# The add of a rotary embedding moved from VectorE to GpSimd, and row statistics taken one block later, in a fused attention and feed-forward kernel

## The diff under test

The add T1 + T2 into QR moves from VectorE to GpSimd (`rotated`), for all 256 blocks. VectorE takes the statistics of block m-1 behind the products of block m, and those of block 15 at "stats". GpSimd adds block a-1 at the second quarter of block a's projection, and block 15 at "stats"; in the prologue it adds 15 blocks in a row, with the load of head 1's weights put behind block 7. Waits are added: the products wait for the add of two blocks before (T1 and T2 have two buffers), and GpSimd's add waits until the head before's QR block has been normalized.

```diff
             def rope(h, m):
                 n, b = h * 16 + m, m % 2
                 w.wait_ge(pq, n + 1)
+                w.wait_ge(qr, n - 1)
                 v.tensor_tensor(T1[b][:], PQ[b][:, 0:256],
...
-                w.wait_ge(t1s, n + 1)
-                w.wait_ge(t2s, n + 1)
-                v.tensor_tensor(QR[:, m * 256:(m + 1) * 256], T1[b][:], T2[b][:],
-                                AOT.add).then_inc(qr, 1)
-                w.wait_ge(qr, n + 1)
+                if m > 0:
+                    row_stats(h, m - 1)
+
+            def row_stats(h, m):
+                w.wait_ge(qr, h * 16 + m + 1)
                 w.wait_ge(hst, 7 * h)
                 for k in range(2):
                     col = 2 * m + k
...
                 elif kind == "stats":
-
-
+                    row_stats(h, MC - 1)
                     w.wait_ge(qst, 32 * (h + 1))
...
-            w.wait_ge(lnc, 11)
-            wload(1)
+
+            def rotated(h, m):
+                n, b = h * 16 + m, m % 2
+                w.wait_ge(t1s, n + 1)
+                w.wait_ge(t2s, n + 1)
+                w.wait_ge(qn, 32 * (h - 1) + 2 * (m + 1))
+                g.tensor_tensor(QR[:, m * 256:(m + 1) * 256], T1[b][:], T2[b][:],
+                                AOT.add).then_inc(qr, 1)
+
+            for m in range(MC - 1):
+                rotated(0, m)
+                if m == 7:
+                    w.wait_ge(lnc, 11)
+                    wload(1)
             for kind, h, a, b in steps():
-                if kind == "wload":
+                if kind == "qkv" and b == 1 and a > 0:
+                    rotated(h, a - 1)
+                elif kind == "stats":
+                    rotated(h, MC - 1)
+                elif kind == "wload":
                     wload(h)
```

## What the kernel has to compute

```python
def apply_rope(x, cos, sin):
    x1, x2 = jnp.split(x, 2, axis=-1)
    return jnp.concatenate([x1 * c - x2 * s, x1 * s + x2 * c], axis=-1)
...
proj = layernorm(x) @ w_qkv                 # x: (2048, 2048), 16 heads of 128
q, k, v = jnp.split(proj, 3, axis=-1)
q, k = apply_rope(q, cos, sin), apply_rope(k, cos, sin)
q, k = layernorm(q, scale, bias), layernorm(k, scale, bias)   # over the 128 of a head
a = tril(einsum('bhnd,bhmd->bhnm', q, k) ** 4)
out = einsum('bhnm,bhmd->bhnd', a / sum(a), v) @ w_out
x = x + layernorm(out)
x = x + layernorm(einsum('bsi,oi->bso', layernorm(x), binarize(weight)) + bias)
```

## The kernel as it stood

| | |
|---|---|
| time, median of 3 runs | 1547.81 us (1547.13 to 1548.67) |
| span of the profiled execution, slowest core | 1546.0 us (cores 1538.2 to 1546.0) |
| TensorE busy, 0 to 1546 us | 1412.0 us (91%) |
| VectorE busy | 1157.2 us (75%) |
| ScalarE busy | 793.8 us (51%) |
| GpSimd busy | 205.5 us (13%) |
| stretch of 150 to 950 us: TensorE, VectorE, ScalarE, GpSimd busy | 766.0, 629.0, 575.1, 141.7 us |
| mean granted TensorE clock, all cores | 0.978 to 0.984 |

### Its profile

One profiled execution on the slowest core, in us unless ns is written; L12 is line 12 of the kernel. 1 busy time (PEld: TensorE's weight loads), 2 busy tenths in 40 slices (PEclk: granted clock), 3 DMA queues, 4 the chain that ended last, 5 costly groups with the idle time before them and its releaser, 6 DMA issues.

```text
span 1546.0 us, 31352 instructions; the slowest of 8 cores (1538.2 to 1546.0 us)
## 1 busy us (share of the span) xinstructions
PE 1412.0 (91%) x9256; PEld 812.0 (53%) x9256; DVE 1157.2 (75%) x3052; ACT 793.8 (51%) x1642; POOL 205.5 (13%) x374
## 2 busy tenths in 40 slices
PE   3668999999999999999999999967899999999996
PEld 1445556666656566566566666534344444444442
DVE  4868878778778778777787787775477777777777
ACT  3771667767776777777677677777000100101101
POOL 1000121212212202112112112121100000000000
PEclk9999999999999999999999999968999999999998
DMA  9544424624625535345337246954844334233222
GB/s 253 198 96 75 83 57 61 117 43 75 106 47 83 88 58 90 70 73 93 62 57 117 49 70 105 156 96 107 245 116 140 95 112 134 95 137 96 96 55 82
DMA packets 181732, 154.13 MB, mean 100 GB/s; under 512 B 164384, under 2 KB 164384, under 8 KB 173376
## 3 DMA queue, kind: packets, MB, share of 16 engines
q0 software_dynamic: 15840, 89.73, 26.3%
q1 hardware_dynamic: 165728, 62.40, 18.7%
HBM read 132.19 MB, written 29.36 MB: 104 GB/s over the span
## 4 chain that ended last, share of the span: by engine, by line
PE 68%; DVE 13%; issue 8%; ACT 5%; DMA 3%; SPq 1%; POOL 0%; DVEq 0%; ACTq 0%; POOLq 0%
PE P L394 32%; PE P L486 14%; PE P L500 12%; PE P L428 5%; PE P L445 5%; ACT XB L783 2%; DVE T L531 2%; DMA QN<-xb 2%; DVE QN L614 1%; DVE T L534 1%; ACT LNXT L753 1%; DVE XB L654 1%; DVE QR L541 1%; DVE QST L548 1%; DVE XB L657 1%
## 5 line engine op out<-in xcount | busy, mean ns | idle before, releaser
L394 PE MATMUL P<-WH,LNXT 128*128 128x384 bf16 x4096 | 763.7, 328 | 54.4 <-ACT LNXT L753 25.7
L394 PEld LDWEIGHTS P<-WH,LNXT 128*128 128x128 bf16 x4096 | 396.5, 98 | 323.3 <-issue 74.7
L783 ACT ACTIVATE XB<-P 128x512 bf16<-128x512 f32 (+3 forms) x640 | 331.0, 522 | 16.1 <-PE P L428 12.6
L788 ACT ACTIVATE S4B<-XB 128x512 bf16<-128x512 bf16 (+3 forms) x379 | 219.5, 579 | 54.6 <-ACT XB L783 2.1
L428 PE MATMUL P<-QFM,KFM 128*128 128x512 bf16 (+3 forms) x640 | 226.3, 360 | 4.7 <-ACT XB L783 3.6
L486 PE MATMUL P<-LNXT,WH 128*128 128x512 bf16 x1024 | 226.1, 382 | 3.2 <-DMA WH<-attn_sc 3.2
L500 PE MATMUL P<-SW,L2F 128*128 128x512 fp8e4 x1024 | 223.3, 379 | 0.0
L531 DVE TENSOR_TENSOR T<-P,CS 128x256 f32<-128x256 f32 x256 | 107.5, 420 | 115.3 <-PE P L394 114.0
L834 POOL TENSOR_TENSOR S4B<-S4B,TRI 128x128 bf16<-128x128 bf16 x160 | 80.8, 506 | 691.0 <-ACT S4B L788 688.8
L486 PEld LDWEIGHTS P<-LNXT,WH 128*128 128x128 bf16 x1024 | 100.7, 98 | 126.1 <-issue 7.1
L500 PEld LDWEIGHTS P<-SW,L2F 128*128 128x128 bf16 x1024 | 100.3, 98 | 120.7
(11 more groups left out here) (100 smaller groups left out, 1078.6 us busy)
## 6 DMA issues: line engine op xcount, KB each, us to landing
WH<-wqkv POOLq DMA_DIRECT2D x16, 1536.0 KB, 15.7
X<-xb POOLq DMA_DIRECT2D x9, 1024.0 KB, 5.1
out<-X POOLq DMA_DIRECT2D x9, 1024.0 KB, 4.5
XB<-fwt POOLq DMA_DIRECT2D x16, 512.0 KB, 9.0
LNXT<-wout POOLq DMA_DIRECT2D x16, 512.0 KB, 12.6
attn_sc<-AFM SPq DMA_DIRECT2D x15, 512.0 KB, 5.0
XB<-xb SPq DMA_DIRECT2D x7, 1024.0 KB, 5.5
WH<-attn_sc POOLq DMA_DIRECT2D x13, 512.0 KB, 5.7
```

What stands on the lines that cost most here:

```text
L394: mm = t.matmul(PQ[m % 2][:, 0:384], LNXT[:, m * E + kc * 128:m * E + (kc + 1) * 128], WH[par][:, kc * 384:(kc + 1) * 384], start=(kc == 0 ...
L783: s.activation(S2B[u % 4][:, 0:nj], PS[u % 4][:, 0:nj], ACTF.Square).then_inc(s2, 1)
L788: s.activation(S4B[u % 8][:, 0:nj], S2B[u % 4][:, 0:nj], ACTF.Square).then_inc(s4, 1)
```

## On the chip

About level: a run takes 0.29% less time than it did.

The changed kernel takes 0.9971 of the time before (95% interval 0.9958 to 0.9985): 4.5 us less, with an interval of 2.3 to 6.5 us; the medians are 1548.2 and 1544.4 us. The profiled execution has a span of 1544.4 us on its slowest core; the mean span of the eight cores went from 1542.2 to 1539.0 us.

The account below looks back on a forecast made before the run. TensorE was taken to bound the rounds (766 of 800 us busy), VectorE counting only where its lateness reaches TensorE. 1547.8 - 6 won + 3 given back = 1544.8 us, rounded to 1544.5, range 1537 to 1553 us.

Parts of the forecast that it names:

- Most of the work taken off VectorE is slack: All blocks: the add occupied VectorE 0.53 us per block, 136 us over 256 blocks, nearly all of it slack.
- The prologue gains nothing: Prologue: ScalarE waits for TensorE's transposes and TensorE for ScalarE, a loop without VectorE's add, so nothing is won.
- a third of the bound, 6 us: Rounds: TensorE's 32 waits for the copy of v shrink by at most 0.53 us each, 17 us; a third counted.
- far case: GpSimd and VectorE slow each other on SBUF, masks and block 15's statistics come late: 0.8 us per head, near 1556 us.
- Each head's start gives back 0.2 us: Head starts: block 15's statistics (0.49 us) stand on VectorE ahead of the factors, costing 3 us over 15 heads.
- The adds delay masks at the heads' ends: Heads' ends, part of the slower case: GpSimd's adds delay masks by up to 1 us.

## Looking back

### Why the prediction was right in its size and partly wrong in its reasons

The main cause of the 4.5 us is one wait of TensorE per head, behind the weight-sign work that VectorE does after block 8 (three instructions that prepare the signs and scales of the feed-forward weights). That work holds VectorE for 4.4 us; ScalarE's copy of v waits for VectorE's second product behind it, and TensorE for that copy. Two things shortened the way there: the row statistics are taken one block late, so that they no longer wait for an add, and the add of block 8 is gone from in front of the weight-sign work. Between the products of block 8 and those of block 9 VectorE needed 6.73 us before, 6.53 with the statistics late alone and 6.42 after the whole change. An ordinary round, from one head's factors to the next head's, followed with 59.88, 59.67 and 59.55 us, and the wait fell from 0.45 to 0.25 us and then below what the timeline lists. The 13 rounds became 5.0 us shorter (778.9 to 773.9 us); the first round gave 1.3 us more, and the last head's start took 2.8 back.

- **"Most of the work taken off VectorE is slack; only its lateness at the copy of v counts."** Right. VectorE's busy time fell by 76.9 us and the kernel's time by 4.5. GpSimd had room for the adds, which took 0.83 us each in the mean where the forecast put about 1 us. With GpSimd adding block 8 alone, 15 of 256 blocks, and the statistics late, an ordinary round took 59.55 us, as with all 256 moved, and the kernel 0.9969 of the time before; that ratio also has no loss at the last head's start in it. With GpSimd adding all but block 8 the wait stayed at 0.26 us and the round at 59.67, just as with no add moved (0.25 and 59.67).
- **"The prologue gains nothing, since ScalarE and TensorE wait for each other there."** Right for its period, 5.5 us before and after. Its end came 0.7 us later in the mean, which is within the spread between cores; the first round, which the forecast didn't treat apart, was 1.3 us shorter, and nearly as much (0.9 us) with only the statistics late. Where in that round it comes from wasn't traced.
- **"The waits shrink because the add, 0.53 us, is gone; a third of the bound, 6 us."** This is the step that failed in part. The size was near (5.0 us in the rounds), the mechanism only in part. The forecast gave the late statistics no part in the gain. With all adds left on VectorE and only the statistics taken a block late, the wait already fell from 0.45 to 0.25 us, the 13 rounds by 2.9 us, and the kernel took 0.998 of the time before. The statistics no longer wait for the result of the add right ahead of them, 0.34 us from start to start instead of 0.53. Moving the add of block 8 took 0.54 us more from in front of the weight-sign work, but gave only 0.11 us more between the products (6.53 to 6.42).
- **The 0.4 us lost there is the collision that the forecast had only as its far case.** GpSimd's add of block 8 starts just after VectorE's 2.29 us sum of two SBUF operands, takes 2.80 us where it has a median of 725 ns, and ends inside VectorE's next pair of normalizations, which takes 1.00 us instead of 0.60. That both happen with the add of block 8 alone on GpSimd, and neither with the adds on VectorE, shows that the add is the cause. The Trainium skill, "SBUF — State Buffer", section "SBUF: two separate sides", says that VectorE and GpSimd share a pair of ports under an exclusive lock, which a VectorE operation takes in a 2-port performance mode, or with two SBUF inputs against a GpSimd one that reads SBUF, and that the one that starts second blocks until the first is through. For the sum and the add the trace agrees with that: the sum runs from 315.85 to 318.14 us and the add from 315.93 to 318.73. The normalization has one SBUF input tensor, and no run here shows in which mode it works; that it gives way is measured, behind the 2.80 us add and behind ordinary ones of 0.72 us, where the pair takes 0.95 us. No run separated the lock from another cause of the same shape. Of what the forecast feared, up to 0.8 us per head and a kernel near 1556 us, the ordinary rounds show no more than these 0.4 us.
- **"Each head's start gives back 0.2 us, 3 us in 15 heads."** The total was nearly right and the place wrong. Ordinary heads gave back nothing visible. One head start did it all: the round from head 14 to head 15 grew from 60.7 to 63.5 us, and from 60.1 to 62.6 on the cores that don't also wait there for the transfer of the transposed k. The forecast had the last add queued behind the last mask and didn't see that in GpSimd's order five loads of output weights, 2.70 us to start, stand between the two. At that point TensorE has no projection left, so its wait for ScalarE's squares grew from 2.16 to 5.17 us. With the add put ahead of the five loads that wait was 2.75 us, the round 60.8 us (60.2 without the wait for k), and the kernel took 0.9956 of the time before.
- **"The adds delay masks at the heads' ends."** They didn't: the waits for the mask on the slowest cores were 19.6 us before and 18.2 after between 100 and 1000 us, and the mask's mean duration fell from 506 to 445 ns.

That the forecast's 1544.5 us came so near the measured median of 1544.4 is in part luck. Its own sum is 1544.8; the 6 us won and the 3 us given back were each near what was measured, but part of the first came from the late statistics, which had no term, and the second came from one place instead of fifteen.

What stays open: the timed ratios of the four experiments overlap in part, so the split between late statistics and the moved add, and the gain of the add put ahead of the loads, rest on the traces more than on the times. The collision's 0.4 us wasn't taken away by a run of its own.

### What to carry to other kernels

Work taken off an engine that is not the bottleneck is worth what it shortens ahead of the one place where the engine is late; find that place first, and move only what stands there, since the other adds here won nothing that shows. Before giving an engine that starts transfers a result that others wait for, read what stands ahead of it in that engine's own order at the ends of the loops, where nothing fills the gap. Putting independent work between two dependent instructions can do as much as moving one of them to another engine: here 0.20 us of the 0.31 at the place that counts.

### What the hardware showed

- A GpSimd add of 128x256 f32 with a median of 725 ns took 2.80 us when it began 0.08 us behind a 2.29 us VectorE sum of SBUF operands. VectorE's pair of normalizations (f32 from SBUF) took 1.00 us beside it instead of 0.60, while its products, with one operand in PSUM, stayed at 0.41 to 0.42 us.
- Beside an ordinary add of 0.72 us the same pair took 0.95 us. In both cases it ended 0.33 to 0.34 us after the add.
- A dependent VectorE instruction started 0.53 us after a 0.43 us add, an independent one 0.34 us after it: waiting for the result cost 0.19 us.
- Starting five transfers took GpSimd 2.70 us, 0.54 us each, in which it did nothing else.
